# Swapping rotary rows by a transfer, and reordering the attention loop of a three-part transformer layer

**Profiler page.** The page is one execution under the profiler, slowest core; times in us unless marked ns, Lnnn a source line. Parts: engine busy times, 40 slices in busy tenths (PEclk is TensorE's granted clock), DMA queues, the critical chain, the costliest instruction groups (busy, mean ns, idle before and its releaser), DMA issues.

```text
span 313.6 us, 5735 instructions; the slowest of 8 cores (311.0 to 313.6 us)
## 1 busy us (share of the span) xinstructions
PE 286.5 (91%) x2108; PEld 234.8 (75%) x2108; DVE 249.4 (80%) x458; ACT 212.4 (68%) x328; POOL 130.4 (42%) x135
## 2 busy tenths in 40 slices
PE   7999998999697788999999899999999889998596
PEld 6876987888465566787787688777786576997595
DVE  4485879797738999998999898989999999840332
ACT  1647633442369989998989897979997879861032
POOL 3472863665432545454445444435444200031123
PEclk9999999999979999999999999999999999999879
DMA  5999500000002997999999999998999999990011
GB/s 138 313 342 299 227 0 0 20 0 3 1 0 52 188 212 104 204 198 185 202 162 193 176 195 181 173 186 168 177 211 151 199 197 184 182 216 18 0 36 33
DMA packets 137532, 44.88 MB, mean 143 GB/s; under 512 B 133600, under 2 KB 136416, under 8 KB 136864
## 3 DMA queue, kind: packets, MB, share of 16 engines
q1 hardware_dynamic: 137216, 44.38, 73.8%
q10 hardware_dynamic: 288, 0.14, 0.2%
HBM read 10.43 MB, written 0.52 MB: 35 GB/s over the span
## 4 chain that ended last, share of the span: by engine, by line
DVE 45%; PE 25%; DMA 13%; ACT 6%; issue 5%; POOL 3%; SPq 2%; DVEq 0%; ACTq 0%; POOLq 0%
DVE split L1265 18%; DVE low_max L1250 17%; DMA pT_odd<-split 7%; PE pair L524 4%; DMA pT_even<-split 3%; PE pre_bank L524 3%; PE bank L539 3%; ACT split L1028 3%; PE s_pair L615 2%; DVE rec L1259 2%; DMA gu_raw<-in_gu 2%; ACT prob L1020 2%; DVE q_lo L779 2%; DVE xn L399 2%; SPq L818 1%
## 5 line engine op out<-in xcount | busy, mean ns | idle before, releaser
L1265 DVE SCALAR_TENSOR_TENSOR split<-prob,rec,split 128x1024 f16<-128x1024 f32 x64 | 81.3, 1270 | 5.3 <-ACT split L1028 5.3
L1028 ACT ACTIVATE split<-prob,rec 128x1024 f16<-128x1024 f32 x64 | 73.2, 1144 | 8.5 <-DMA pT_even<-split 3.5
L1020 ACT ACTIVATE prob<-s_pair,low_max 128x1024 f32<-128x1024 f32 x32 | 35.6, 1111 | 11.3 <-DVE low_max L1250 11.3
L1250 DVE TENSOR_REDUCE low_max<-pre_bank 128x1 f32<-128x1024 f32 x32 | 38.9, 1217 | 4.7 <-PE pre_bank L1379 4.7
L1250 DVE TENSOR_REDUCE low_max<-s_pair 128x1 f32<-128x1024 f32 x32 | 39.0, 1218 | 1.4 <-PE s_pair L1379 1.4
L1020 ACT ACTIVATE prob<-pre_bank,low_max 128x1024 f32<-128x1024 f32 x32 | 35.6, 1112 | 4.0 <-DVE low_max L1250 3.9
L1379 PE MATMUL pre_bank<-kst_hi,q_lo 128*128 128x512 f32 x64 | 22.6, 435 | 7.2 <-ACT prob L1020 7.2
L914 POOL TENSOR_TENSOR rotated<-xn,qcs 32x512 f32<-32x512 f32 x14 | 19.9, 1419 | 20.4 <-DVE split L1265 20.4
L1379 PE MATMUL s_pair<-kst_hi,q_lo 128*128 128x512 f32 x64 | 23.4, 446 | 3.9 <-ACT prob L1020 3.7
L646 POOL TENSOR_TENSOR h_lo<-hid,h_hi 128x256 fp32r<-128x256 f32 x10 | 7.2, 734 | 46.6 <-ACT h_hi L639 46.6
L914 POOL TENSOR_TENSOR rotated<-q_sb,qcs 32x512 f32<-32x512 f32 x12 | 17.3, 1443 | 15.4 <-DVE split L1265 15.4
(11 more groups left out here) (217 smaller groups left out, 798.5 us busy)
## 6 DMA issues: line engine op xcount, KB each, us to landing
qn_raw<-in_qn SPq DMA_DIRECT2D x2, 1024.0 KB, 15.1
ow_raw<-in_ow SPq DMA_DIRECT2D x1, 2048.0 KB, 20.9
kvu<-in_kvu SPq DMA_DIRECT2D x1, 1024.0 KB, 10.6
qp_raw<-in_qp SPq DMA_DIRECT2D x1, 1024.0 KB, 20.1
dn_raw<-in_dn SPq DMA_DIRECT2D x1, 768.0 KB, 14.6
x<-in_x SPq DMA_DIRECT2D x2, 256.0 KB, 3.6
gu_raw<-in_gu SPq DMA_DIRECT2D x2, 256.0 KB, 6.6
gu_raw<-in_gu SPq DMA_DIRECT2D x1, 512.0 KB, 7.8
```

Source lines behind the costliest of these rows:

```text
L1020: nc.scalar.activation(prob[i % PROB_BUFS][:, :], S_PAIR[i % 2], ACT.Exp, bias=low_max[n % 2][:, b:b + 1], accum_out=total[n % 2][:, b:b + ...
L1028: nc.scalar.activation(split[i % SPLIT_BUFS][:, 0, :], prob[i % PROB_BUFS][:, :], ACT.Copy, scale=rec[n % 2][:, b:b + 1]).then_inc(at.phi, 1)
L1250: nc.vector.reduce_max(low_max[n % 2][:, b:b + 1], S_PAIR[i % 2], AX, negate=True).then_inc(at.mx, 1)
L1265: nc.vector.scalar_tensor_tensor(split[i % SPLIT_BUFS][:, 1, :], prob[i % PROB_BUFS][:, :], rec[n % 2][:, b:b + 1], split[i % SPLIT_BUFS][ ...
```

**Old kernel.**

- median of 3 runs: 315.89 us (315.46 to 316.87)
- the profiled execution's own time: 315.36 us
- its span, slowest core: 313.6 us
- TensorE matmul busy: 286.5 us (91%)
- VectorE busy: 249.4 us (80%)
- ScalarE busy: 212.4 us (68%)
- GpSimd busy: 130.4 us (42%)
- VectorE busy from 160 to 200 and from 200 to 240 us: 37.30 and 38.72 us
- ScalarE busy in the same stretches: 34.29 and 35.77 us
- GpSimd busy in the same stretches: 18.19 and 19.49 us

**Task.**

```python
x = x + 0.5 * ffn(layernorm(x))      # ffn: silu(x Wg * gs) * (x Wu * us), then Wd * ds; 256 -> 704 -> 256
x = x + attention(layernorm(x))
x = x + 0.5 * ffn(layernorm(x))

def attention(x):                    # x: 4 x 1024 x 256, 16 heads
    q = x @ q_w.T                    # per head 128 plain and 64 rotary columns
    kvc = x @ kv_down_w.T            # 64 latent columns and 64 rotary key columns shared by the heads
    kv = (norm(kvc[:64]) * ln_g + ln_b) @ kv_up_w.T      # k_nope and v, 128 each per head
    q_pe, k_pe = rope(q_pe), rope(k_pe)                  # [x1*c - x2*s, x2*c + x1*s]
    probs = softmax(query @ key.T / sqrt(192))
    return (probs @ v) @ out_w.T
```

**Modification.** The swap of the two halves of the rotary rows, which two GpSimd operations on 32 partitions made, is made by two transfers on SyncE's queue, so one GpSimd operation on 64 partitions multiplies by the sines. It subtracts where it added, since the table's signs belong to the source rows. GpSimd also forms the low part of the queries in the loop, in place of VectorE. On TensorE, the projection and the output come after a turn's first scores, and the two context halves after the second and third scores; the second half of a context came a turn later before. ScalarE's copies move with them. In the tail, idle transposes (`keep_warm`) are put at three places, and the last norm's transpose and split are made in two halves of 128 columns.

```diff
--- before.py
+++ after.py
@@ -58,13 +58,13 @@
 NORMS = [0, 2, 4, 6] + [0, 2, 6, 4] + [0, 2]
 KEYS, LAST = 4, 8
 PROB_BUFS, SPLIT_BUFS, TURNED_BUFS = 3, 4, 2
-Q_BUFS, LEAD_Q, TURNS = 3, 3, 4
-assert TURNS == HG
+Q_BUFS, LEAD_Q, TURNS = 3, 3, 3
 LAG_V = 2
 SECOND_NORM = NG - LEAD_Q
 GU = 2 * INTER
 GU_PIECES = [(0, 2 * P), (2 * P, 4 * P), (4 * P, 8 * P), (8 * P, GU)]
 WARM_UP = (28, 4, 12)
+WARM_END = (8, 12, 8)
 GU_DVE = 2
 
 
@@ -207,6 +207,7 @@
         self.qp = sem("at_qp")
         self.qlat = sem("at_qlat")
         self.rope = sem("at_rope")
+        self.swap = sem("at_swap")
         self.turn = sem("at_turn")
         self.qtok = sem("at_qtok")
         self.qhi = sem("at_qhi")
@@ -421,6 +422,31 @@
                                     ).then_inc(ln.lo, 1)
 
 
+        def last_bank(k):
+            return [bank[6], bank[3]][k][:, 0:HC]
+
+        def last_norm_transpose(pe):
+            m = LAST + 1
+            pe.wait_ge(ln.xn, m + 1)
+            for k in range(KH):
+                for t in range(HT):
+                    ins = pe.transpose(last_bank(k)[:, t * P:(t + 1) * P], xn[:, m % 2, t, k * P:(k + 1) * P], ident[:, :])
+                ins.then_inc(ln.xT, 1)
+
+        def last_norm_high(act):
+            hi, _ = split_of(LAST + 1)
+            for k in range(KH):
+                act.wait_ge(ln.xT, LAST + 2 + k)
+                nc.scalar.activation(hi[:, k, :], last_bank(k), ACT.Copy).then_inc(ln.hi, 1)
+
+        def last_norm_low(dve):
+            hi, lo = split_of(LAST + 1)
+            for k in range(KH):
+                dve.wait_ge(ln.hi, LAST + 2 + k)
+                nc.vector.tensor_tensor(lo[:, k, :], last_bank(k), f32(hi[:, k, :]), ALU.subtract
+                                        ).then_inc(ln.lo, 1)
+
+
         N_FOLD = NH // HG
 
         def fold_query(pe, q):
@@ -612,6 +638,8 @@
                 tok = slice(e * HC, (e + 1) * HC)
                 terms = [(a, b, k) for k in range(KH) for a, b in products(gu_hi, gu_lo, xT_hi, xT_lo)]
                 for n, (a, b, k) in enumerate(terms):
+                    if e == 1 and j == 0 and n == len(terms) // KH:
+                        pe.wait_ge(ln.lo, LAST + e + 2)
                     ins = pe.matmul(gu2_bank(e, j)[:, at_col:at_col + HC], a[:, k, col:col + P], b[:, k, tok],
                                     start=(n == 0), stop=(n == len(terms) - 1))
             ins.then_inc(f2.gu, 1)
@@ -819,9 +847,20 @@
                                            split[i % SPLIT_BUFS].rearrange("q s k -> q (s k)")
                                            ).then_inc(at.turned[i % SPLIT_BUFS], 16)
 
+                def swap_queries(n):
+                    sp.wait_ge(at.qlat, n + 1)
+                    if n == LEAD_Q:
+                        sp.wait_ge(at.qtok, LEAD_Q)
+                    reach(sp, at.turn, TURNS * (n - LEAD_Q))
+                    middle = LAT + HALF
+                    for to, here in ((slice(LAT, middle), slice(middle, P)), (slice(middle, P), slice(LAT, middle))):
+                        sp.dma_start(rotated[to, :, :], raw_queries(n)[here, :, :]).then_inc(at.swap, 16)
+
                 for n in range(NG):
                     for b in range(HG):
                         turn_probabilities(n, b)
+                        if b == 0 and n + LEAD_Q < NG:
+                            swap_queries(n + LEAD_Q)
                 store(sp, 0, 1)
                 store(sp, 2, 2)
                 sp.wait_ge(stored, 48)
@@ -894,38 +933,45 @@
                 low_queries(pool, nc.gpsimd, 2)
 
                 turned_q = xn[:, 0, :, :]
-                middle = LAT + HALF
-                products_of = ((turned_q, slice(LAT, P), slice(LAT, P), 0), (rotated, slice(LAT, middle), slice(middle, P), 1),
-                               (rotated, slice(middle, P), slice(LAT, middle), 1))
-
-                def turn_queries(n, k):
-
-                    done = TURNS * (n - LEAD_Q) + k
-                    if k == 0:
-                        pool.wait_ge(at.qlat, n + 1)
-                        if n == LEAD_Q:
-                            pool.wait_ge(ld.qcs, 16)
-                            pool.wait_ge(ln.xT, KEYS + 4)
-                            pool.wait_ge(at.qlo, LEAD_Q)
-                    pool.wait_ge(at.plo, done + 1)
-                    raw = raw_queries(n)
-                    if k < TURNS - 1:
-                        out, to, here, table = products_of[k]
-                        nc.gpsimd.tensor_tensor(out[to, :, :], raw[here, :, :],
-                                                qcs[here, n // PAIRS, table, :].unsqueeze(1
-                                                    ).to_broadcast([here.stop - here.start, 2, HC]), ALU.mult
-                                                ).then_inc(at.turn, 1)
-                    else:
-                        nc.gpsimd.tensor_tensor(raw[LAT:P, :, :], turned_q[LAT:P, :, :], rotated[LAT:P, :, :], ALU.add
-                                                ).then_inc(at.turn, 1)
-                    pool.wait_ge(at.turn, done + 1)
+                here = slice(LAT, P)
+
+                def table_of(n, k):
+                    return qcs[here, n // PAIRS, k, :].unsqueeze(1).to_broadcast([DPE, 2, HC])
+
+                def by_cosine(n):
+                    pool.wait_ge(at.qlat, n + 1)
+                    if n == LEAD_Q:
+                        pool.wait_ge(ld.qcs, 16)
+                        pool.wait_ge(ln.xT, KEYS + 4)
+                        pool.wait_ge(at.qlo, LEAD_Q)
+                    nc.gpsimd.tensor_tensor(turned_q[here, :, :], raw_queries(n)[here, :, :], table_of(n, 0), ALU.mult
+                                            ).then_inc(at.turn, 1)
+                    pool.wait_ge(at.turn, TURNS * (n - LEAD_Q) + 1)
+
+                def by_sine(n):
+                    pool.wait_ge(at.swap, 32 * (n - LEAD_Q + 1))
+                    nc.gpsimd.tensor_tensor(rotated[here, :, :], rotated[here, :, :], table_of(n, 1), ALU.mult
+                                            ).then_inc(at.turn, 1)
+                    pool.wait_ge(at.turn, TURNS * (n - LEAD_Q) + 2)
+
+                def turn_queries(n):
+                    nc.gpsimd.tensor_tensor(raw_queries(n)[here, :, :], turned_q[here, :, :], rotated[here, :, :], ALU.subtract
+                                            ).then_inc(at.turn, 1)
+                    pool.wait_ge(at.turn, TURNS * (n - LEAD_Q) + 3)
 
                 for n in range(NG):
                     for b in range(HG):
-                        g, k = divmod(block(n, b) - 1, TURNS)
-                        if 0 <= g < NG - LEAD_Q:
-                            turn_queries(g + LEAD_Q, k)
-                        if (n, b) == (SECOND_NORM, 2):
+                        reach(pool, at.plo, block(n, b))
+                        if b == 0 and LEAD_Q <= n + 2 < NG:
+                            turn_queries(n + 2)
+                        if b == 1 and n + 3 < NG:
+                            by_cosine(n + 3)
+                        if b == 2 and LEAD_Q <= n + 2 < NG:
+                            low_queries(pool, nc.gpsimd, n + 2)
+                            pool.wait_ge(at.qlo, n + 3)
+                        if b == 3 and n + 3 < NG:
+                            by_sine(n + 3)
+                        if (n, b) == (SECOND_NORM, 1):
                             norm_root(pool, LAST)
                             pool.wait_ge(ln.rstd, LAST + 1)
                 for e in range(2):
@@ -1063,16 +1109,15 @@
                             round_off(n, b - 1)
                         elif n:
                             round_off(n - 1, HG - 1)
+                        if b == 2 and n >= LAG_V:
+                            context_out(n - LAG_V)
                         if b == 2 and n and n + LEAD_Q - 1 < NG:
                             queries_out(n + LEAD_Q - 1)
-                        if b == 1 and n + LEAD_Q < NG:
+                        if b == 0 and n + LEAD_Q < NG:
                             latent_queries(n + LEAD_Q)
-                        if b == 0 and n > LAG_V:
-                            context_out(n - LAG_V - 1)
                     if n == SECOND_NORM + 1:
                         norm_high(act, LAST)
                 round_off(NG - 1, HG - 1)
-                context_out(NG - 3)
                 for j in range(4):
                     second_gate(act, 0, j)
                     if j:
@@ -1084,7 +1129,7 @@
                 second_gate(act, 0, 5)
                 second_hidden_high(act, 0, 5)
                 context_out(NG - 1)
-                norm_high(act, LAST + 1)
+                last_norm_high(act)
                 for j in range(MT + 1):
                     if j < MT:
                         second_gate(act, 1, j)
@@ -1304,9 +1349,7 @@
                             remainder(n, b - 1)
                         elif n:
                             remainder(n - 1, HG - 1)
-                        if b == 3 and n and n + LEAD_Q - 1 < NG:
```

(29 more changed lines are left out.)

**Predicted.** The prediction took four nearly level engines, VectorE first, to bound the loop, with TensorE, ScalarE and transfers close behind. Gains of 4.5 + 2.2 + 0.5 = 7.2 us led from 315.9 to about 308.7; it predicted 309.0 us, range 304.5 to 314.5.

**Effect.** Slower: a run takes 0.61% more time than it did.

The changed kernel took 318.42 us (318.12 to 318.74, 4 runs), against 316.0 us for the kernel before on the same chip: a ratio of 1.0061, with a 95% interval of 1.0034 to 1.0089. It is slower by 0.6%, and 309.0 us had been predicted. The profiled execution took 318.65 us, with a span of 316.9 us. Executions that a lower clock on one die made slower are left out of every time and ratio here, and every ratio is against the kernel before on the same chip.

What follows compares the result with a forecast made beforehand.

Steps and rivals of the forecast that it cites:

- contexts finishing earlier would shorten the loop: Attention loop: contexts finish two blocks earlier, so transposing transfers start as blocks come and VectorE's wait shrinks; no separate size.
- the order and the relief of VectorE together: Attention loop: 9.0 us leaves VectorE and waits shrink; 0.3 to 0.4 us a turn remains, about 4.5 us over 13.
- its bound: Attention loop: TensorE and ScalarE need about 10.5 us a turn each, the transfers 10.25 us, which limits the gain.
- the transfers' term: SyncE's queue in the attention loop: the transfers take 10.25 us a turn with the swaps now among them.
- its way to the slower side: Two swaps cost 2 us a turn, queue-bound loop over 12 us a turn, about 322 us; slower by over 0.5%: 0.08.
- The second failed step: Attention loop: GpSimd, half idle, takes the 0.69 us low part in 13 turns and gives up one of four rotary operations.
- a forecast of 2.7: Tail: warm turns during the last norm's wait give back about 2.2 us, the norm cut in halves about 0.5 us.

**Why the prediction was wrong.**

The main cause of the slower kernel is the two small transfers a turn that swap the rotary rows. With them left out and all else kept (the sine product then reads unswapped rows), the kernel took 310 us in place of 318.4, or 0.974 of the kernel before on the same chip in place of 1.006; with one of the two it took 313.9 us (0.993).

**The forecast that contexts finishing earlier would shorten the loop was right, and the share was misplaced.** With the rotary work as before the change and only the new order and the new tail, the kernel took 311.6 us, 0.980 of the kernel before on that chip, and the loop was 4.5 us shorter on core 7 and 2.5 us on core 0. The prediction had 4.5 us for the order and the relief of VectorE together; without transfers the two gave 6.5 us on core 7 (178.5 to 172.0) and 4.6 us on core 0. The chain of that loop is nearly all TensorE, so its bound was also named, if put too low: a turn takes 11.1 us there, and the prediction had about 10.5 us for TensorE.

**The step that failed is the transfers' term: the sum put them at "10.25 us with the swaps now in their queue", which prices the swaps at nothing.** Those 10.25 us were the length of four transposes alone. In the trace after, the pair takes another 1.6 to 2.0 us of SyncE's stream, and the stream, issuing without a pause, needs 11.8 us a turn (23.7 for two). The prediction had the swaps as its way to the slower side, at 2 us a turn and 322 us, and gave a slower kernel 8%. It reasoned from the length of the issues in the burst, saw the stream nearly full, and still added to it. Nor do the bytes matter: with a sixteenth of them the loop on core 7 stayed at 182.3 us, against 181.8.

**The second failed step took GpSimd as half idle and its operations as free.** Before, every rotary operation on GpSimd was released by the end of a remainder, and three of four ran beside a maximum, which reads PSUM; the fourth met VectorE's low part of the queries (0.69 us) and took 1.60 us. The sine product now waits for the swap, by up to 5.2 us, and starts wherever the swap lands; the sum mostly follows at once. On core 7, 15 of the 64 remainders then take 1.8 to 2.3 us and not 1.27, and VectorE's busy time rose from 250.4 to 254.6 us though 9.0 us of low parts had left it. The Trainium skill, in "SBUF — State Buffer", section "SBUF: two separate sides", says that a VectorE instruction with two SBUF inputs and a GpSimd instruction that reads SBUF take a shared port pair as an exclusive lock, and the one that starts first holds it for its whole length. The trace agrees: the first keeps its 1.27 or 1.29 us, the second takes 1.86 to 2.38; in the kernel before, the 1.60 us beside the low part is the same.

**Taking away one cost did not help.** With GpSimd's operations put one block later the remainders were back at 1.28 us on core 7, and the kernel took 320.8 us (1.010 of the kernel before, the changed one 1.006), since the roundings and contexts waited for transposes. With the swaps issued by GpSimd, the roundings of core 0 waited for no transfer, but its remainders took 1.57 us in the mean, and the kernel 322.1 us (1.020). The changed kernel's remainders on that core took 1.44 us, so what the stretch alone costs at that size stays open. On the changed kernel's core 7 both are on the chain of waits between 160 and 230 us: transposes hold 33% of it and remainders 20%; on core 0 transposes hold 7% and remainders 37%. Before, the two had 27% and 25% on core 7, and 24% each on core 0. So the cores now meet different limits, and their spans, 311.0 to 313.6 us before, lie between 311.3 and 316.9; why it is these cores is not known.

**The low parts were worth moving.** With them back on VectorE and the transfers kept, the kernel took 321.8 us (1.012), and the loop on core 7 went from 181.8 to 185.9 us, on core 0 from 178.2 to 180.4.

**The tail did what was forecast, up to a point.** The granted clock stayed at 1.00 from 280 us on, that is at 2.4 GHz, where it had been 0.75 on core 0 and 0.71 on core 7 between 290 and 300 us. The first 24 gate and up matmuls behind the last norm took 2.98 us and not 5.49. From the last attention output's addition to the end, core 7 went from 23.2 to 20.1 us: 3.0 us against a forecast of 2.7. But the stretch ahead of that grew by 1.8 us (275.6 to 289.85 before, 280.7 to 296.77 after), 0.87 of it for eight warm turns that stand on the chain where TensorE was busy anyway, so the tail as a whole gave 1.2 us there. And entering the loop costs more with the projection between the first two scores: from the first maximum to the first remainder core 7 takes 8.0 us and not 6.9.

What stays open is how the swaps hold up the transposes: by SyncE's issuing, or on the transfer engines. Issued by ScalarE they stopped that engine, once for 3.0 us (331.4 us), so that run can't tell. Issued by GpSimd, the waits for transposes went on core 0; on core 7 they stayed, and the transposes took 5.8 us to land and not 5.0, which speaks for a part of each. The Trainium skill, in "DMA: Bandwidth & Descriptors", section "Issuing engines are not separate DMA queues", says that transfers started by ScalarE, SyncE or GpSimd all run on the same 16 DMA engines and interleave there, whichever engine started them. Core 7 of that run fits this; core 0, at 5.0 us to landing, doesn't show it.

**What to carry to other kernels.**

Before a small transfer is put among large ones that issue back to back, price it by the stream's free time per turn and by the number of transfers, not by its bytes. Before work goes to GpSimd, look at what VectorE does at that very moment: beside an operation that reads PSUM it is free, beside one with two SBUF inputs it stretches one of the two, and a wait for a transfer moves it from one to the other. Where several limits are close, take the whole addition out first and change its parts one by one afterwards; here other places for GpSimd's operations, other issuers and fewer bytes each left the kernel slow, and only fewer transfers made it faster.

**What was not expected of the hardware.**

Two transfers of 4 KB between transposes cost core 7's loop as much as two of 64 KB (182.3 and 181.8 us, against 172.0 with none), and a single one of 64 KB cost it 2.7 us of the 9.8, but core 0 3.0 of 6.2. Issuing two transfers held up ScalarE's own stream for 2.27 us, while GpSimd spent 1.03 us on the same two. And cores that run the same program met different limits in one execution: 33% of the chain in waits for transposes on one, 7% on another.
